# Two attentions with their accumulator banks dealt out anew: maxima tiles of up to 1024 keys, exponentials of one head

## The edit

The maxima tiles go to the two double banks, up to 1024 keys in one tile that one reduction reads, in a ring of two; nothing is joined, except for the first step of the causal attention, whose tiles are still computed beside the projections in pieces of up to 512. The transposed scores go to banks 0 to 2, one head in each, in a ring of three, and each head has its own exponential. Bank 3 keeps the values. `LEAD` is counted in the new tiles. The first projection of the next layer moves to other banks.

```diff
+def wide_units(causal):
+    return [(h, qt, (qt + 1) * P if causal else SEQ) for h in range(QUAD) for qt in range(QT)]
 UNITS = [a_units(False), a_units(True)]
+WIDE = [wide_units(False), wide_units(True)]
 GROUPS = [b_groups(False), b_groups(True)]
-RING = 3
+B_RING = 3
+PV_BANK = 3
+A_RING = 2
 LAG = 1
 HEAD_TILES = 2 * QT
 FIRST = 3
-LEAD = [16, 12]
+LEAD = [8, 8]
 class Then:
@@ -291,6 +274,8 @@
         bank = [ctx.enter_context(nc.psum_tensor(f"bank{i}", [P, CHUNK], F32)) for i in range(4)]
         pair = [ctx.enter_context(nc.psum_tensor(f"pair{i}", [P, 2, CHUNK], F32)) for i in range(2)]
         banks = [b[:, :] for b in bank] + [pair[i // 2][:, i % 2, :] for i in range(4)]
+        wide = [p[:, :, :].rearrange("p a t -> p (a t)") for p in pair]
+        max_rows_bank = pair[0][0:QUAD * QT, 0, 0:P]
         s_x0 = sem("s_x0")
@@ -322,9 +307,10 @@
         def mix_bank(l, i, t, first=False):
-            return 1 + t % 2 if first else 2 + t % 2 if l < 2 else TT * (i % 2) + t
+            return 4 + t % 2 if first else 2 + t % 2 if l < 2 else TT * (i % 2) + t
         place = lambda l, i: i % 2 if l == 2 else 0
+        b_bank = lambda nb, st, g, h: (QUAD * (nb * st + g) + h) % B_RING
         chunk_sem = lambda l, n, i: F[l][f"{n}_in{i if l == 2 else 0}"]
         turn = lambda l, i: 0 if l == 2 else i
@@ -702,35 +688,35 @@
                 ends = [n for n, q in enumerate(groups) if q[3]]
-                def exponentials(it, g):
+                def exponentials(it, st, g):
                     off = groups[g][2]
-                    for p in range(2):
-                        act.wait_ge(S["s_ready"], START + 2 * nb * it + 2 * g + p + 1)
-                        if p == 0:
+                    for h in range(QUAD):
+                        act.wait_ge(S["s_ready"], START + QUAD * (nb * it + g) + h + 1)
+                        if h == 0:
                             act.wait_ge(S["pv_done"], START + nb * it + g - 1)
-                        act.activation(pr[:, g % 2, 2 * p:2 * p + 2, off:], pair[p][:, :, off:], ACT.Exp,
+                        act.activation(pr[:, g % 2, h, off:], banks[b_bank(nb, st, g, h)][:, off:], ACT.Exp,
                                        scale=SCALE).then_inc(S["e_done"], 1)
                 def evacuate(it, qh):
                     act.wait_ge(S["pv_done"], START + nb * it + ends[qh] + 1)
                     act.wait_ge(S["cx_free"], START + it)
-                    copy(cx[:, qh], banks[RING]).then_inc(S["cx"], 1)
-                def step_(it, more):
+                    copy(cx[:, qh], banks[PV_BANK]).then_inc(S["cx"], 1)
+                def step_(it, st, more):
                     for g in range(1, nb):
-                        exponentials(it, g)
+                        exponentials(it, st, g)
                         if g == ends[0] + 1:
                             evacuate(it, 0)
                     if more:
-                        exponentials(it + 1, 0)
+                        exponentials(it + 1, st + 1, 0)
                     evacuate(it, 1)
-                exponentials(0, 0)
+                exponentials(0, 0, 0)
                 with act.Fori(0, (STEPS - 1) // NSTAGE) as u:
                     for r in range(NSTAGE):
-                        step_(u * NSTAGE + r, True)
-                step_(STEPS - 1, False)
+                        step_(u * NSTAGE + r, r, True)
+                step_(STEPS - 1, (STEPS - 1) % NSTAGE, False)
             front(0)
             act.wait_ge(D["code_out"], START + 4 * DMA * KT)
@@ -1001,27 +987,26 @@
                 before[0] = base + per * CHUNKS - 8
             def attention(l):
-                S, units = A[l], UNITS[l]
-                na = len(units)
+                S, units, n0, na = A[l], UNITS[l], len(UNITS[l]), len(WIDE[l])
                 base = before[0]
                 def maxima(it):
-                    for k in range(na):
-                        tile_maximum(l, it, k, banks[k % RING])
-                    join(it)
+                    for k, (h, qt, n) in enumerate(WIDE[l]):
+                        dve.wait_ge(S["a_ready"], START + n0 + 1 + (na + 1) * (it - 1) + k + 1)
+                        dve.reduce_max(mmx[:, h, qt:qt + 1], wide[k % A_RING][:, 0:n], AX).then_inc(S["a_used"], 1)
                     negate(it)
-                def join(it):
-                    dve.wait_ge(S["a_used"], START + na * (it + 1))
+                def join():
+                    dve.wait_ge(S["a_used"], START + n0)
                     q0 = min(qt for _, qt, _, only, _, _ in units if not only)
                     dve.tensor_tensor(mmx[:, :, q0:], mx[:, 0, :, q0:], mx[:, 1, :, q0:], ALU.max).then_inc(S["mm"], 1)
                 def negate(it):
-                    dve.wait_ge(S["a_ready"], START + (na + 1) * (it + 1))
+                    dve.wait_ge(S["a_ready"], START + n0 + 1 + (na + 1) * it)
                     dve.wait_ge(S["mload"], START + 2 * DMA * it)
-                    rows = banks[na % RING][0:QUAD * QT, 0:P]
+                    rows = max_rows_bank
                     dve.tensor_scalar(mrow[:, 0], rows, -1.0, None, ALU.mult).then_inc(step, 1)
                     dve.wait_ge(step, base + it + 1)
                     dve.scalar_tensor_tensor(out=mrow[:, 1], in0=rows, scalar=-1.0, in1=mrow[:, 0],
@@ -1035,7 +1020,7 @@
                 if l:
-                    join(0)
+                    join()
                 negate(0)
                 maxima(1)
                 maxima(2)
@@ -1249,50 +1234,60 @@
                 chunk(CHUNKS - 1, False)
             def attention(l):
-                S, units, groups = A[l], UNITS[l], GROUPS[l]
-                na, nb, causal = len(units), len(groups), l == 1
+                S, units, groups = A[l], WIDE[l], GROUPS[l]
+                n0, na, nb, causal = len(UNITS[l]), len(units), len(groups), l == 1
                 def ring_tile(it, st, k):
-                    if k < RING:
-                        pe.wait_ge(S["a_used"], START + na * it)
+                    if k == 0:
                         pe.wait_ge(S["mrow"], START + it)
+                    pe.wait_ge(S["a_used"], START + n0 + na * (it - 1) + max(k - A_RING + 1, 0))
+                    h, qt, n = units[k]
+                    for k0 in range(0, n, CHUNK):
+                        w = min(CHUNK, n - k0)
+                        o, diagonal = pair[k % A_RING][:, k0 // CHUNK, 0:w], causal and k0 + w == n
+                        ins = pe.matmul(o, qst[l][st][0:SROWS, h, qt * P:(qt + 1) * P],
+                                        kst[l][st][0:SROWS, h, k0:k0 + w], start=True, stop=not diagonal)
+                        if diagonal:
+                            ins = pe.matmul(o[:, w - P:], idb[:, :], upb[:, :], start=False, stop=True)
+                    ins.then_inc(S["a_ready"], 1)
+                def maxima_rows(it):
+                    if type(it) is int and it == 0:
+                        pe.wait_ge(S["mm"], START + (1 if causal else QUAD))
                     else:
-                        pe.wait_ge(S["a_used"], START + na * it + k - RING + 1)
-                    score_tile(l, st, k, banks[k % RING])
-                def maxima_rows(it):
-                    pe.wait_ge(S["mm"], START + it + (1 if causal else QUAD))
-                    pe.transpose(banks[na % RING][0:QUAD * QT, 0:P], mmx[:, :, :].rearrange("p h q -> p (h q)"), ident)\
+                        pe.wait_ge(S["a_used"], START + n0 + na * it)
+                    pe.transpose(max_rows_bank, mmx[:, :, :].rearrange("p h q -> p (h q)"), ident)\
                         .then_inc(S["a_ready"], 1)
                 def transposed_scores(it, st, g, p):
                     qh, kt, off, _ = groups[g]
-                    pe.wait_ge(S["e_done"], START + 2 * nb * it + (2 * g + p - 1 if g else 0))
                     diagonal = causal and kt * P >= qh * CHUNK
-                    for n in range(2):
-                        h = 2 * p + n
-                        ins = pe.matmul(pair[p][:, n, off:], kst[l][st][0:BROWS, h, kt * P:(kt + 1) * P],
+                    for h in (2 * p, 2 * p + 1):
+                        pe.wait_ge(S["e_done"], START + QUAD * nb * it + max(QUAD * g + h - B_RING + 1, 0))
+                        o = banks[b_bank(nb, st, g, h)]
+                        ins = pe.matmul(o[:, off:], kst[l][st][0:BROWS, h, kt * P:(kt + 1) * P],
                                         qst[l][st][0:BROWS, h, qh * CHUNK + off:(qh + 1) * CHUNK],
                                         start=True, stop=not diagonal)
                         if diagonal:
-                            ins = pe.matmul(pair[p][:, n, off:off + P], idb[:, :], lob[:, :], start=False, stop=True)
-                    ins.then_inc(S["s_ready"], 1)
+                            ins = pe.matmul(o[:, off:off + P], idb[:, :], lob[:, :], start=False, stop=True)
+                        ins.then_inc(S["s_ready"], 1)
                 def weigh_values(it, st, g):
```

(12 more changed lines are left out.)

## The computation

```python
x = L0_attn_x
xn = layernorm(x)
x = x + attn0(xn) + ffn0(xn)
xn = layernorm(x)
x = x + attn1(xn) + ffn1(xn)

def attention(q, k, v):                      # per sequence and head
    scores = einsum('bhqd,bhkd->bhqk', q, k) / sqrt(16)
    # attn1 only: scores = where(key <= query, scores, -inf)
    return einsum('bhqk,bhkd->bhqd', softmax(scores), v)
```

## The kernel as it stood

| | before |
|---|---|
| median of 3 runs | 2301.54 us (2287.6 to 2319.21) |
| span of the profiled execution | 2290.9 us |
| TensorE busy | 2073.8 us (91%) |
| VectorE busy | 1449.7 us (63%) |
| ScalarE busy | 965.1 us (42%) |
| TensorE, VectorE, ScalarE busy from 900 to 1150 us (first attention) | 244.05, 215.20, 169.56 us of 250 |
| the same from 1900 to 2100 us (causal attention) | 191.45, 152.01, 116.29 us of 200 |

### Profiler output for the unedited kernel

How to read it: one execution, slowest core, us unless ns; L and a number is a source line. 1 busy time by engine, 2 the same in 40 slices (tenths; PEclk the granted TensorE clock), 3 DMA queues, 4 the chain that set the end, 5 groups by cost and what they waited for, 6 DMA issues and landing times. The chain is left out here.

```text
span 2290.9 us, 34583 instructions
## 1 busy us (share of the span) xinstructions
PE 2073.8 (91%) x10480; PEld 804.3 (35%) x10480; DVE 1449.7 (63%) x2678; ACT 965.1 (42%) x1232; POOL 291.2 (13%) x473
## 2 busy tenths in 40 slices
PE   5889885779999999999999999989989999999996
PEld 3445431222222222222222234434434434444432
DVE  4475444557888878888887142333657777777732
ACT  2112010003666667666666621121236555556540
POOL 1000100001111111111111221010012112122220
PEclk9999997788999999999999999999989999999998
DMA  6234257554223422254320052442435345465235
GB/s 214 97 112 114 80 152 124 127 125 93 46 44 55 72 44 46 44 100 75 50 46 7 9 156 85 117 99 76 119 68 86 58 72 86 66 120 86 48 83 166
DMA packets 170599, 198.47 MB, mean 87 GB/s; under 512 B 23537, under 2 KB 117745, under 8 KB 168433
## 3 DMA queue, kind: packets, MB, share of 16 engines
q1 hardware_dynamic: 141544, 144.83, 30.2%
q0 software_dynamic: 20960, 36.22, 7.2%
q10 hardware_dynamic: 7976, 15.69, 2.3%
HBM read 131.12 MB, written 65.01 MB: 86 GB/s over the span
## 5 line engine op out<-in xcount | busy, mean ns | idle before, releaser
L712 ACT ACTIVATE arena<-pair 128x1024 f32<-128x1024 f32 (+3 forms) x896 | 790.1, 930 | 481.1 <-PE pair L1276 306.5
L900 DVE TENSOR_REDUCE mx<-bank 128x1 f32<-128x512 f32 x1472 | 877.3, 650 | 171.8 <-PE bank L1082 128.5
L1082 PE MATMUL bank<-arena 96*128 96x512 bf16 (+1 forms) x1488 | 489.5, 368 | 4.5 <-DVE mx L900 2.2
L1276 PE MATMUL pair<-arena 98*128 98x512 bf16 (+3 forms) x1552 | 445.5, 367 | 27.5 <-issue 21.5
L1290 PE MATMUL bank<-arena 128*32 128x512 f32 (+3 forms) x3104 | 390.4, 575 | 5.1 <-ACT cx L610 4.7
L1082 PEld LDWEIGHTS bank<-arena 96*128 96x128 bf16 x1488 | 122.8, 97 | 392.4 <-DVE mx L900 248.6
L543 POOL DMA_DIRECT2D ctx<-cx x256 | 125.4, 491 | 896.2 <-ACT cx L610 868.2
L1075 PE MATMUL pair<-arena,wqkv 128*128 128x512 f32 x512 | 232.1, 604 | 5.2 <-ACT arena L610 3.0
L1276 PEld LDWEIGHTS pair<-arena 98*128 98x128 bf16 x1552 | 147.8, 99 | 206.9 <-issue 38.7
L900 DVE TENSOR_REDUCE mmx<-bank 128x1 f32<-128x128 f32 (+3 forms) x256 | 116.0, 486 | 52.8 <-PE bank L1085 52.5
L658 ACT ACTIVATE arena<-pair,bqk 128x512 f32<-128x512 f32 x64 | 44.0, 687 | 248.8 <-PE pair L1075 168.3
(11 more groups left out here) (128 smaller groups left out, 1562.4 us busy)
## 6 DMA issues: line engine op xcount, KB each, us to landing
arena<-q_parts SPq DMA_DIRECT2D x162, 128.0 KB, 4.3
arena<-k_parts SPq DMA_DIRECT2D x162, 128.0 KB, 7.1
v_ones<-arena SPq DMA_DIRECT2D x32, 512.0 KB, 3.2
arena<-v_ones SPq DMA_DIRECT2D x27, 512.0 KB, 9.8
q_parts<-arena SPq DMA_DIRECT2D x32, 384.0 KB, 2.6
k_parts<-arena SPq DMA_DIRECT2D x32, 384.0 KB, 2.5
wqkv<-code_halves SPq DMA_DIRECT2D x9, 1024.0 KB
res<-arena SPq DMA_DIRECT2D x32, 256.0 KB, 2.0
```

Of the source, the lines that this page charges most:

```text
L712: act.activation(pr[:, g % 2, 2 * p:2 * p + 2, off:], pair[p][:, :, off:], ACT.Exp, scale=SCALE).then_inc(S["e_done"], 1)
L900: dve.reduce_max(o, tile[:, 0:n], AX).then_inc(A[l]["a_used"], 1)
L1082: ins = pe.matmul(o[:, 0:n], qst[l][st][0:SROWS, h, qt * P:(qt + 1) * P], kst[l][st][0:SROWS, h, k0:k0 + n], start=True, stop=not diagonal)
L1276: ins = pe.matmul(pair[p][:, n, off:], kst[l][st][0:BROWS, h, kt * P:(kt + 1) * P], qst[l][st][0:BROWS, h, qh * CHUNK + off:(qh + 1) * CHUNK],
```

## Measured

Slower: a run takes 3.4% more time than it did.

| | before | after |
|---|---|---|
| median of 4 runs | 2295.26 us | 2376.99 us (2363.4 to 2389.66) |
| ratio, 95% interval | | 1.034 (1.0271 to 1.0409) |
| span of the profiled execution | 2290.9 us | 2376.8 us |
| TensorE busy | 2073.8 us | 2118.8 us |
| VectorE busy | 1449.7 us | 1399.7 us |

The change is slower by 3.4%. An attention is measured from its first transpose of the maxima to the start of its last copy out of the value bank. The two spans differ by 85.9 us, and the attentions hold 28.1 + 53.5 = 81.6 of them. Over the whole execution the granted clock is the same, but not within the stages. Two score matmuls that last 0.60 us together at 2.4 GHz last 1.06 us at 1.2 GHz (from 547.70 us on, kernel after), so a stretch at 1.2 GHz costs at most about half of its length.

A forecast was written before the change was run, and what follows sets the result against it. The prediction took TensorE to bound both attentions. From 2301.5 us it added 26 and 19 us of fourth-head waiting (first and causal attention) and took off 16 us at step turns: 2330 us, range 2280 to 2385 us.

The forecast's parts named there:

- the first mechanism: In the ring of three banks, the fourth head's scores wait for the first head's exponential: 0.1 us a group.
- TensorE bounds both attentions, and no matmul goes away: Both attentions: TensorE sets the time, 2.84 us for four heads mid-first attention, and the change removes no matmul.
- The fourth head's scores wait for the first head's exponential: Ring of three: bank free after 1.09 us; estimated new waiting 0.1 us in 256 first-attention groups, 26 us.
- ScalarE fits its four exponentials into a group: Attention groups: four exponentials of about 0.60 us, 2.4 of 2.84 us, replace two of 1.02; ScalarE isn't the bound.
- The same ring costs 19 us in the causal attention: Causal attention, 192 groups: the fourth head's wait adds 19 us; less work between heads, but narrow exponentials are shorter.
- VectorE gains and is off the path: Maxima tiles: two reductions of 0.69 us become one below 1.3 us, off the path since VectorE already waits for TensorE.
- The wait at the turn of a step goes, 16 us in 32 steps: At step turns, joining two half maxima goes, saving 0.5 us each over 32 steps, 16 us at most.

## Afterwards

### Why the prediction was wrong

It forecast 2330 us, 1.3% slower, with 2280 to 2385 as its range; the kernel takes 2377 us, 3.4% slower (1.0271 to 1.0409). The direction and the first mechanism were right, the size was not: of some 29 us forecast, 82 came, 28 in the first attention and 53 in the causal one. "Late" below means how much later TensorE starts a matmul than the one before it allows, added up over an attention; "before" is the kernel before the change.

- **TensorE bounds both attentions, and no matmul goes away: right.** The matmul counts are the same, and the late starts of TensorE rise by 21 us in the first attention and 51 in the causal one, where the stages grew by 28.1 and 53.5. The clock differs too: TensorE stood at 1.2 GHz for 41.0 us of the first attention (30.7 before) and 23.9 of the causal one (30.7 before), which can add up to 5 us to the one and take up to 3 from the other.
- **The fourth head's scores wait for the first head's exponential, since the heads have a ring of three banks; 0.1 us a group, 26 us in the first attention: the mechanism right, the size in part by luck.** The prediction's own figures, 1.09 us until the bank is free against 1.10 us of other starts, gave no wait; the 0.1 us was added without a row behind it. Measured, the round trip is 1.16 us against 1.09: 0.50 us until ScalarE starts, 0.60 of exponential and 0.06 until the next matmul, which the prediction left out. That makes 0.07 us in 185 of the 256 groups, 12.7 us in all. Another 15.6 us come from 34 groups with no maxima tile between the heads, which it didn't treat apart. All of the fourth head's late starts there are 30.8 us (none before). With its scores issued behind the values the group was back at 2.84 us. With tiles of 512 keys beside the new exponentials the wait grew to 0.28 us a group and the stage to 834.9 us.
- **ScalarE fits its four exponentials into a group: right.** It is idle 30% of the first attention's middle, and moving the fourth head's scores took the wait away with as many exponentials.
- **The same ring costs 19 us in the causal attention: too small.** The fourth head starts 42 us late there (none before), nearly all in the 104 of 192 groups without a maxima tile between the heads; the waits of the other heads fell, so that all transposed scores are 30 us later. Narrow groups wait as well (0.21 us idle for the fourth head even at 128 and 256 queries): ScalarE starts 0.41 us after a first head of 128 queries and 0.50 us after one of 512, while the heads' scores follow one another every 0.12 us in place of 0.22.
- **VectorE gains and is off the path: this is the step that failed.** The prediction weighed VectorE's work (two reductions of 0.69 us for one of 1.22, less in all), put its ring at nothing, and didn't ask when it hands a bank back. With two wide tiles in place of three narrow ones, TensorE waits for one whole long reduction before the tile after next. In the causal attention a tile of 1024 keys is followed by 128 and 256, and TensorE stood up to 0.8 us at such a place; 42 tiles of 256 keys account for 38 us of late starts, and all maxima tiles together start 29 us later than before. With reductions of at most 512 keys the stage fell from 602.1 to 580.5 us, with the order of the tiles turned in every second head to 581.4, with tiles of 512 keys in four single banks to 565.2.
- **The wait at the turn of a step goes, 16 us in 32 steps: wrong for the most part.** From 700 to 1150 us TensorE waited 4.8 us in 9 turns for the join of the half maxima; it now waits 4.1 us in 9 turns, for VectorE before the first maxima tiles behind the transpose. In the causal attention the only such wait before was one of 2.6 us at its start, so there was nothing to win in its 15 turns.

The main cause of the measured 82 us: the banks taken for wide maxima and single heads leave rings too short for the round trips. Three banks against 1.16 us for the heads cost 73 us of late starts of the fourth head (31 + 42), and two banks against a reduction of 1.22 us cost 32 us at the maxima tiles (29 of them causal), less some 33 us of other waits that fell. With both waits relieved at once, by reductions of at most 512 keys and the fourth head's scores behind the values, the kernel took 2319.5 us, 0.9% over before. The remaining 30 us of the causal attention are for the most part (24 us) late starts of maxima tiles and scores. Issuing the fourth head's scores late gave, alone, only 2 us there. Its trace shows where the 42 us of the fourth head went: the next heads in the ring start 19 us later instead, the maxima tiles 7, the maxima transposes and the values 11, and TensorE stood at 1.2 GHz for 10 us more, worth up to 5. Why the late starts pass on in just these amounts stays open.

### What to carry to other kernels

A ring of accumulator banks has to cover producer, hand-over and consumer: add the time from a matmul's start to its reader's start and the reader's length, and compare it with what TensorE has to do before it comes back to that bank, in the leanest group and not only in the usual one. Wider reads save the fixed part of each call on an engine that was not the bound, and pay with buffers; where tile sizes vary, look at the largest tile followed by the smallest. Read a change by stage, too: one experiment moved the total by 4 us and its two stages by -37 and +34. And compare the granted clock of the stages before a gain is put down to the change: here it was worth up to 10 us in one stage.

### What the runs showed of the hardware

- From the start of a score matmul of 512 columns to the start of the exponential that reads it 0.50 us passed, and about 0.06 us from the end of the exponential to the next matmul in its bank; the round trip was 1.16 us in two kernels with quite different work between.
- The profile's idle time for TensorE hides delays below the modelled overlap of 0.16 us: in the first attention 0.07 us in each of 185 groups, 12.7 us in all, show only as a length of 0.67 in place of 0.60 us and as idle time of the weight loads.
